# Two transformer layers on one core: expert rows of the second half on ScalarE, next norm ahead of the largest logits, values projected in its wait

**Trace summary.** The page is one execution under the profiler, slowest core; times in us unless marked ns, Lnnn a source line. Parts: engine busy times, 40 slices in busy tenths (PEclk is TensorE's granted clock), DMA queues, the critical chain, the costliest instruction groups (busy, mean ns, idle before and its releaser), DMA issues.

```text
span 1426.2 us, 26111 instructions
## 1 busy us (share of the span) xinstructions
PE 1345.0 (94%) x7590; PEld 1146.4 (80%) x7592; DVE 971.8 (68%) x2406; ACT 858.6 (60%) x2246; POOL 866.3 (61%) x1059
## 2 busy tenths in 40 slices
PE   6899999999999999999999988899999999999954
PEld 5788888888888888888888777677888888888741
DVE  6455656565656665665665667579777777877898
ACT  3565565655565666656665652576777777677641
POOL 7575575575575664664764553457766767667452
PEclk9999999999999999999999998899999999999976
DMA  4010010010010100110110010111211111111001
GB/s 127 9 60 16 1 60 16 11 47 15 22 44 7 37 29 7 37 29 7 38 36 14 24 46 8 38 45 46 67 44 37 51 45 51 44 37 51 8 1 59
DMA packets 27877, 49.01 MB, mean 34 GB/s; under 512 B 4145, under 2 KB 4401, under 8 KB 27826
## 3 DMA queue, kind: packets, MB, share of 16 engines
q1 hardware_dynamic: 27826, 48.38, 11.1%
HBM read 46.27 MB, written 2.10 MB: 34 GB/s over the span
## 4 chain that ended last, share of the span: by engine, by line
PE 80%; DVE 12%; ACT 3%; issue 2%; POOL 2%; DMA 0%; DVEq 0%; SPq 0%; ACTq 0%; POOLq 0%
PE q_bank L301 9%; PE q_bank L303 9%; PE q_bank L302 9%; PE d_bank L301 6%; PE d_bank L303 6%; PE d_bank L302 6%; PE o_bank L301 4%; PE o_bank L303 3%; PE o_bank L302 3%; PE t_bank L530 3%; PE s_bank L1062 3%; PE s_bank L301 3%; PE s_bank L303 2%; PE s_bank L302 2%; PE o_bank L342 2%
## 5 line engine op out<-in xcount | busy, mean ns | idle before, releaser
L470 POOL TENSOR_TENSOR probs<-probs,rs 128x512 f32<-128x512 f32 x128 | 133.5, 1043 | 199.6 <-DVE rs L803 199.6
L688 ACT ACTIVATE probs<-s_bank,nb,rq 128x320 f32<-128x320 f32 x256 | 156.5, 618 | 158.8 <-DVE nb L794 158.8
L301 PE MATMUL q_bank<-xT_lo,wq_hi 128*128 128x512 f32 x480 | 196.2, 409 | 6.0 <-DVE vc_lo L904 3.9
L302 PE MATMUL q_bank<-xT_hi,wq_lo 128*128 128x512 f32 x480 | 190.8, 398 | 0.0
L303 PE MATMUL q_bank<-xT_hi,wq_hi 128*128 128x512 f32 x480 | 190.6, 397 | 0.0
L317 POOL TENSOR_TENSOR rq<-rq_var,mhalf 128x8 f32<-128x8 f32 x64 | 105.6, 1650 | 96.6 <-DVE rq_var L350 96.6
L843 DVE TENSOR_TENSOR qT_lo<-q_bank,qT_hi 128x512 fp32r<-128x512 f32 x60 | 41.5, 692 | 165.1 <-ACT sq L333 165.1
L325 POOL TENSOR_TENSOR sq<-sq 128x512 f32<-128x512 f32 x64 | 82.7, 1292 | 116.8 <-ACT sq L333 116.6
L333 ACT ACTIVATE sq<-q_bank 64x512 f32<-64x512 f32 x240 | 142.3, 593 | 9.1 <-PE t_bank L342 6.0
L790 DVE TENSOR_REDUCE nmx<-s_bank 128x1 f32<-128x320 f32 x256 | 113.1, 482 | 2.6 <-PE s_bank L303 0.6
L301 PEld LDWEIGHTS q_bank<-xT_lo,wq_hi 128*128 128x128 f32 x480 | 90.7, 189 | 29.8 <-DVE vc_lo L904 6.1
(11 more groups left out here) (349 smaller groups left out, 4224.0 us busy)
## 6 DMA issues: line engine op xcount, KB each, us to landing
raw_a<-in_wq SPq DMA_DIRECT2D x64, 256.0 KB, 2.6
raw_a<-in_wkv SPq DMA_DIRECT2D x32, 256.0 KB, 2.7
raw_o<-in_wo SPq DMA_DIRECT2D x32, 256.0 KB, 2.8
raw_o<-in_wo SPq DMA_DIRECT2D x8, 512.0 KB, 3.7
raw_a<-in_wo SPq DMA_DIRECT2D x8, 512.0 KB, 3.6
xs<-in_x SPq DMA_DIRECT2D x8, 256.0 KB, 5.3
out<-xs SPq DMA_DIRECT2D x8, 256.0 KB, 2.1
fwv<-in_fw SPq DMA_DIRECT2D x4, 256.0 KB, 2.7
```

Source lines behind the costliest of these rows:

```text
L301: pe.matmul(dst, lhs[0], rhs[1], start=start, stop=False)
L302: pe.matmul(dst, lhs[1], rhs[0], start=False, stop=False)
L470: pool.tensor_tensor(p2[:, :, 0:256], p2[:, :, 0:256], r2.to_broadcast([P, 2, 256]), ALU.mult)\
L688: act.activation(probs[:, par, j, 0:320], s_bank[j % 2][:, 0:320], ACT.Exp, bias=nb[:, par, j:j + 1], scale=rq[:, head, tile:tile + 1], ac ...
```

**Old kernel.**

| | us |
|---|---|
| median of 3 runs | 1427.14 (1423.04 to 1427.5) |
| the profiled execution | 1428.01 |
| its span | 1426.2 |
| TensorE busy (share of the span) | 1345.0 (94%) |
| VectorE busy | 971.8 (68%) |
| ScalarE busy | 858.6 (60%) |
| GpSimd busy | 866.3 (61%) |

**Task.**

```python
x = x + tanh(g_xattn[0]) * attention0(layernorm(x), ctx)   # queries, keys and values of 32 / 8 / 8 heads of 128
x = x + tanh(g_ffn[0]) * experts(layernorm(x))             # below
x = x + tanh(g_xattn[1]) * attention1(layernorm(x), ctx, mask)  # keys and values from the 64 context rows alone
x = x + tanh(g_ffn[1]) * mxfp4_linear(layernorm(x))

def experts(flat):                                         # 1024 x 512, 64 experts
    scores = softmax(flat @ router_weight.T + router_bias)
    topk_w, topk_idx = top_k(scores, 8)
    w_sum = topk_w.sum(axis=-1, keepdims=True)
    w_dense = zeros((T, E)).at[arange(T)[:, None], topk_idx].add(topk_w)
    return flat * w_sum + w_dense @ expert_bias
```

**Change tried.**

- The expert rows of tiles 4 to 7 are normalised by ScalarE as scale * x + shift, with scale = rstd and shift = -mean * rstd, made by GpSimd (moe_shift), between ScalarE's copies of the transposed rows; VectorE normalises tiles 0 to 3 alone.
- GpSimd adds the own rows of tiles 2 and 3 ahead of the norm of the second half.
- In slot 4 VectorE does the first half's next norm and its low parts, and the low parts of the values, before the largest logits of the second half; ScalarE does its high parts ahead of moe_exp.
- The values of group 0 are projected in slot 4 into d_bank, after the first four transposes, and no longer in slot 6.
- The second half's next norm and transposes move from slot 0 of group 0 into slots 6 and 7 of the filling group, ahead of the last filling query; the first scores wait for three queries and no longer for four. Some PSUM banks of the transposes change.

```diff
@@ -78,6 +78,7 @@
...
+        shift = sb("shift", [P, 2, HT])
@@ -858,7 +859,7 @@
                 last = at(g, s, LAST, 7)
                 if last:
                     inverse_sum(1)
-                    moe_normalize(dve, 0)
+                    moe_normalize(dve)
                 if at(g, s, GROUPS, 1):
                     moe_largest(dve, 0)
                     moe_chosen(dve, 0)
@@ -971,12 +972,12 @@
         def attn1_pool(pool, L):
             def slot(g, s):
                 u, k, par = g * SLOTS + s, g * SLOTS + s + 4, s % 2
-                if at(g, s, -1, 2):
-                    moe_own_add(pool, 0)
                 if at(g, s, -1, 4):
                     norm_pool(pool, 2, [0])
                 if at(g, s, -1, 5):
                     moe_own_add(pool, 1)
+                if at(g, s, -1, 6):
+                    norm_pool(pool, 2, [1])
                 if 3 <= s < 7 and not filling(g):
                     piece1(pool, L, g + 1, s - 1)
                 if s in (1, 2) and not filling(g):
@@ -1005,8 +1006,6 @@
                     pool.wait_ge(L.wo_hi, g * HPG + (HPG + h + 1))
                     pool.tensor_tensor(wo_s[1][:, h, :], raw_o[:, h % 2, :], wo_s[0][:, h, :].bitcast(F32),
                                        ALU.subtract).then_inc(L.o_conv, 1)
-                if at(g, s, -1, 7):
-                    norm_pool(pool, 2, [1])
                 for i in range(WT):
                     for part in range(2):
                         if at(g, s, *W_ROUND[i][part]):
@@ -1043,15 +1042,20 @@
                         moe_router(pe, i)
                     for i in range(HT):
                         pre1_columns(pe, i)
+                    values_project(pe, L, -1, d_bank)
                     pe.wait_ge(tr_lo, NCT + TILES + HT)
                 if at(g, s, -1, 5):
                     moe_kept(pe, 1)
                 if at(g, s, -1, 6):
+                    pe.wait_ge(L.vt_lo, 1)
                     for i in range(HT, TILES):
                         moe_mix(pe, i)
+                if at(g, s, -1, 7):
+                    for i in range(HT, TILES):
+                        pre1_columns(pe, i)
                 if exists(u, UNITS):
                     if isinstance(u, int) and u == 0:
-                        pe.wait_ge(L.q_lo, 4)
+                        pe.wait_ge(L.q_lo, 3)
                     wait(pe, L.q_lo, g * 8 + (s // 4 * 4 + 2 * hp + 2))
                     wait(pe, L.kt_lo, g * 2 + (b // 2 + 1))
                     wait(pe, L.nb_ready, u - 1)
@@ -1082,13 +1086,9 @@
                         mm = three(pe, misc[:, 0:HD], [x[:, c, bp * P:(bp + 1) * P] for x in cT],
                                    [x[:, c, 0:HD] for x in wkv_s], c == 0, c == NC - 1)
                     mm.then_inc(L.kv_mm, 1)
-                if s == 6 and exists(g + 1, GROUPS):
-                    pe.wait_ge(L.a_conv, g * 6 + 8)
+                if s == 6 and exists(g + 1, GROUPS) and not filling(g):
                     pe.wait_ge(L.kt_lo, g * 2 + 3)
-                    for c in range(NC):
-                        mm = three(pe, misc[:, 0:2 * P], [x[:, c, HD:2 * HD] for x in wkv_s],
-                                   [x[:, c, :] for x in cT], c == 0, c == NC - 1)
-                    mm.then_inc(L.vt_mm, 1)
+                    values_project(pe, L, g, misc)
 
                 if exists(w, UNITS):
                     gw = g + 1 if s == 7 else g
@@ -1100,8 +1100,6 @@
                           [x[:, h, :] for x in wo_s], True, True).then_inc(L.vw_mm, 1)
 
                 if at(g, s, 0, 0):
-                    for i in range(HT, TILES):
-                        pre1_columns(pe, i)
                     pe.wait_ge(tr_lo, NCT + 2 * TILES)
                 for i in range(WT):
                     if at(g, s, *W_COLUMNS[i]):
@@ -1153,6 +1151,31 @@
...
+        def values_high(act, L, g, src):
+            act.wait_ge(L.vt_mm, g + 2)
+            wait(act, L.vw_mm, g * 8 + 8)
+            act.copy(vT[0][:, 0, :], src[:, 0:2 * P])
+            for r in range(2):
+                ins = act.copy(vT[0][:, 1, :].rearrange("p (a r n) -> p a r n", a=2, r=2)[:, :, r, :],
+                               src[:, 0:2 * P].rearrange("p (a r n) -> p a r n", a=2, r=2)[:, :, 1 - r, :])
+            ins.then_inc(L.vt_hi, 1)
+
+        def values_low(dve, L, g, src):
+            dve.wait_ge(L.vt_hi, g + 2)
+            dve.tensor_tensor(vT[1][:, 0, :], src[:, 0:2 * P], vT[0][:, 0, :].bitcast(F32), ALU.subtract)
+            for r in range(2):
+                hi, lo = [x[:, 1, :].rearrange("p (a r n) -> p a r n", a=2, r=2)[:, :, r, :] for x in vT]
+                half = src[:, 0:2 * P].rearrange("p (a r n) -> p a r n", a=2, r=2)[:, :, 1 - r, :]
+                ins = dve.tensor_tensor(lo, half, hi.bitcast(F32), ALU.subtract)
+            ins.then_inc(L.vt_lo, 1)
+
+        def values_project(pe, L, g, dst):
+            pe.wait_ge(L.a_conv, g * 6 + 8)
+            for c in range(NC):
+                mm = three(pe, dst[:, 0:2 * P], [x[:, c, HD:2 * HD] for x in wkv_s],
+                           [x[:, c, :] for x in cT], c == 0, c == NC - 1)
+            mm.then_inc(L.vt_mm, 1)
+
@@ -1165,14 +1188,18 @@
                     moe_kept_copy(act, 0)
                 if at(g, s, -1, 4):
                     for i in range(HT, TILES):
-                        moe_column_copy(act, i)
-                    moe_exp(act, 1)
+                        moe_rows_act(act, i)
+                        if i > HT:
+                            moe_column_copy(act, i - 1)
+                    moe_column_copy(act, TILES - 1)
                     for i in range(HT):
                         pre1_high(act, i)
+                    values_high(act, L, -1, d_bank)
+                    moe_exp(act, 1)
                 if at(g, s, -1, 5):
                     moe_kept_copy(act, 1)
                     moe_own_scaled(act, 1)
-                if at(g, s, 0, 0):
+                if at(g, s, -1, 7):
                     for i in range(HT, TILES):
                         pre1_high(act, i)
                 for i in range(WT):
@@ -1200,15 +1227,8 @@
...
+                if s == 6 and exists(g + 1, GROUPS) and not filling(g):
+                    values_high(act, L, g, misc)
@@ -1259,19 +1279,21 @@
                 if at(g, s, -1, 2):
                     stats(dve, 1, [1])
                     moe_own(dve, 0)
-                    moe_normalize(dve, 1)
                 if at(g, s, -1, 4):
                     moe_mixed(dve, 0)
                     stats(dve, 2, [0])
+                    pre1_columns_dve(dve, 0)
+                    values_low(dve, L, -1, d_bank)
                     moe_largest(dve, 1)
-                    pre1_columns_dve(dve, 0)
                     moe_chosen(dve, 1)
                 if at(g, s, -1, 6):
                     moe_mixed(dve, 1)
+                    stats(dve, 2, [1])
+                    for i in range(HT, TILES):
+                        pre1_normalize(dve, i)
                 if at(g, s, -1, 7):
-                    stats(dve, 2, [1])
-                if at(g, s, 0, 0):
-                    pre1_columns_dve(dve, 1)
+                    for i in range(HT, TILES):
+                        pre1_low(dve, i)
 
                 if exists(u, UNITS):
                     dve.wait_ge(L.s_low, u + 1)
@@ -1302,14 +1324,8 @@
...
+                if s == 6 and exists(g + 1, GROUPS) and not filling(g):
+                    values_low(dve, L, g, misc)
@@ -1472,15 +1488,15 @@
                     pre_low(dve, t - 2)
             stats(dve, 0, [1])
 
-        pre1_bank = [s_bank[0], s_bank[1], t_bank[0], q_bank, d_bank, t_bank[1], q_bank, d_bank]
+        pre1_bank = [s_bank[0], s_bank[1], t_bank[0], t_bank[1], d_bank, t_bank[1], q_bank, t_bank[0]]
 
         def pre1_rows(t):
             return xn1[:, t % HT, :]
 
         def pre1_columns(pe, t):
-            pe.wait_ge(xn_ready, 2 * TILES + t + 1)
+            pe.wait_ge(xn_ready, TILES + HT + t + 1)
             if t == TILES - 1:
-                pe.wait_ge(tr_lo, NCT + TILES + HT + 1)
+                pe.wait_ge(layers[1].ssq_var, 1)
             for c in range(NC):
                 mm = pe.transpose(pre1_bank[t][:, c * P:(c + 1) * P], pre1_rows(t)[:, c * P:(c + 1) * P], ident[:, :])
             mm.then_inc(tr_mm, 1)
@@ -1489,19 +1505,23 @@
...
+        def pre1_normalize(dve, t):
+            if t >= HT:
+                dve.wait_ge(tr_mm, NCT + TILES + t - HT + 1)
+            normalize(dve, 2, t, pre1_rows(t)).then_inc(xn_ready, 1)
+
+        def pre1_low(dve, t):
+            hi, lo = cols(xT, t)
+            dve.wait_ge(tr_hi, NCT + TILES + t + 1)
+            dve.tensor_tensor(lo, pre1_bank[t][:, :].rearrange("p (c n) -> p c n", c=NC), hi.bitcast(F32),
+                              ALU.subtract).then_inc(tr_lo, 1)
+
+                    pre1_normalize(dve, h * HT + i)
+                    pre1_low(dve, h * HT + i - 2)
...
@@ -1748,6 +1768,9 @@
```

(25 more changed lines are left out.)

**After the run.** About level: a run takes 0.38% less time than it did.

| | before | after |
|---|---|---|
| median, us | 1425.2 (1420.64 to 1428.49, 19 runs) | 1418.85 (1414.65 to 1424.39, 19 runs) |
| profiled execution, us | 1428.01 | 1423.81 |

After to before is 0.9962, 95% interval 0.995 to 0.9974: 5.4 us faster (3.7 to 7.1). Both profiled executions lie near the slow end of their kernel, and their spans differ by 4.2 us.

What follows compares the result with a forecast made beforehand. Between the layers TensorE was taken as the limit, held by a chain over VectorE's norms and largest logits; 7.4 us gross (1.89 + 1.40 + 1.51 + 2.62) less 5 us of new waits kept 2.5, giving 1424.5 us, range 1418.5 to 1430.

Steps and rivals of the forecast that it cites:

- gross gain of 7.4 us: TensorE between the layers: waits of 1.89, 1.40 and 2.62 us removed, plus 1.51 us for the moved values.
- 5 us of new waits: TensorE between the layers: new idling for the kept weights and for the second half's rows gives back 5 us.
- ScalarE's normalising of the second half's expert rows gives the router nothing: Router: ScalarE still waits for rstd and GpSimd's shift; start within half a us of 883.24, again 6.92 us at low clock.
- The wait of 1.89 us ahead of the next transposes goes: TensorE behind the router: the first half's mixing, statistics and rstd finish under the router, removing 1.89 us of waiting.
- the values fill the 1.40 us behind them: TensorE after the next transposes: the values, moved from 907.48 to 908.99, fill most of a 1.40 us wait.
- The wait of 2.62 us for the fourth query goes: TensorE between the layers: its 2.62 us wait for the fourth query disappears.
- The largest logits come perhaps 8 us later: VectorE: the largest logits, at 890.20 before, come behind norm, split and values, perhaps 8 us later.
- The kept weights come 1 to 2 us later than before: Behind the later largest logits: kept weights come 1 to 2 us later and TensorE idles for them.
- TensorE waits 3 to 4 us for the second half's rows: Ahead of the last filling query: rows transposed a slot sooner, TensorE waits 3 to 4 us for statistics and rstd.
- The other side: Both new waits drop the clock, a query projection and the mixing run at half speed, 1432 us; slower was given 0.14.
- same: Whole kernel: outcome that the time stays the same as before, given chance 0.5.
- faster: Whole kernel: outcome that the time is faster than before, given chance 0.36.

**Why the direction was right and the size too small.**

**Main cause.** The gain of 5.4 us (ratio 0.9962, 0.995 to 0.9974) has two parts. The one that is shown, and by its figures the larger, is no scheduling at all: the diff declares a tile for the shifts, 32 bytes in each partition, ahead of the tiles of the queries and weights, and so displaces them in on-chip memory. (This follows from the order of declaration; no run reads an address.) With this tile alone, unused, in the kernel before, the time fell by 3.1 us (ratio 0.9978, 0.9964 to 0.9992), although TensorE's idle time between the layers was not shorter in its trace, 11.1 us against 10.2. With the whole change but the tile declared last, so that all other tiles stand where they stood before, 2.0 us of the gain were left (0.9986, 0.9971 to 1.0001), which is not clear of none. The two add up to 5.1; their intervals overlap. Most of the displacement's effect lies in the query projection: the distance from one matmul's start to the next's is 233.8 to 234.0 ns in the three kernels with the old addresses and 232.2 to 232.3 in the five with the new ones. The 1440 such matmuls into their own bank times 1.65 ns make 2.4 us, an estimate, and they lie on TensorE, which hardly waits there (2.5 us of 390 in the second layer's loop before): a round of that loop, with 96 of them, took 55.53 instead of 55.67 us.

**The second part, the waits, came near the forecast by luck.** The prediction set a gross gain of 7.4 us against 5 us of new waits and kept 2.5. Its gross counts the values twice: moving 1.51 us of work into a wait of 1.40 us takes that wait away and no more, so the 1.40 and the 1.51 are not both gained. Without the 1.51 its own figures give 5.9 us gross and 0.9 net. The waits that it named came out like that: 5.91 us went (1.89, 1.40 and 2.62) and 5.11 us came (2.25 and 2.86). TensorE's idle time between the layers still fell by 2.0 us, from 10.2 to 8.2, because waits that the sum did not list gave some 1.3 us more: 1.40 us ahead of the first query projection of the second layer's group 0 became 1.04, two of 0.35 and 0.19 us between the second half's transposes went, and 1.75 us for the expert rows became 1.35. That the whole change with the tile declared last also measured 2.0 us adds little, since its interval reaches from 4.1 us faster to 0.1 slower, and in its trace the idle time was 9.1 us.

Step by step:
- *ScalarE's normalising of the second half's expert rows gives the router nothing; it starts within half a microsecond of before.* Not quite: counted from the first transposes of kept weights it started 10.6 us behind them instead of 9.75, so it lost 0.85 us; and it ran at the low clock again, 6.93 us.
- *The wait of 1.89 us ahead of the next transposes goes, and the values fill the 1.40 us behind them.* Both are gone from the trace.
- *The wait of 2.62 us for the fourth query goes.* It is gone, and the move of the second half that removes it is the part of the reordering whose gain shows in a time: alone it made the kernel 2.4 us faster (0.9983, 0.9973 to 0.9994), with a higher mean clock, 0.981 against 0.977; the change without it, new addresses and all, was 0.9994 of before (0.9981 to 1.0007).
- *The largest logits come perhaps 8 us later.* Counted as above they came 7.5 us later, 24.2 us instead of 16.7.
- *The kept weights come 1 to 2 us later than before, and TensorE idles.* It idled for 2.25 us, and they came 1.0 us later, counted as above.
- *TensorE waits 3 to 4 us for the second half's rows.* It waited 2.86 us in the changed kernel and 3.3 to 4.0 in the four other kernels that have this move.
- *The other side: both new waits drop the clock, and the time is 1432 us.* The clock did drop at both, to the lower of its two levels, 1.2 GHz, and the kernel was not slower. These windows of the changed kernel (PE, PEld, DVE, ACT, POOL busy us and instructions, granted clock, DMA share, GB/s) show 0.87 where the kept weights had been waited for and 0.66 where the rows were:

```profile
880.00:890.00 10.00, 9.93 (x47) 9.53 (x47) 2.58 (x9) 2.39 (x5) 1.27 (x2) 0.50 0.00 0
890.00:900.00 10.00, 7.60 (x41) 6.03 (x39) 7.71 (x28) 5.43 (x13) 0.38 (x1) 0.84 0.01 2
900.00:910.00 10.00, 10.00 (x32) 6.33 (x31) 5.95 (x10) 5.53 (x9) 8.37 (x7) 0.87 0.07 26
910.00:920.00 10.00, 7.14 (x41) 6.92 (x39) 7.53 (x18) 4.62 (x8) 4.14 (x4) 0.66 0.32 106
920.00:930.00 10.00, 8.96 (x49) 7.34 (x48) 5.62 (x13) 6.14 (x13) 3.68 (x5) 1.00 0.01 2
```

Before, the windows from 920 to 940 us were at 0.66 and 0.83; after, they are at 1.00:

```profile
920.00:930.00 10.00, 7.77 (x32) 6.21 (x33) 5.62 (x13) 4.07 (x9) 3.33 (x4) 0.66 0.00 0
930.00:940.00 10.00, 9.58 (x46) 7.75 (x45) 5.19 (x16) 4.42 (x11) 3.25 (x4) 0.83 0.01 2
```

The low clock only changed its place: 23.9 us of it in this stretch in both profiled executions.

**The step that failed** is a term that the sum didn't have: the new tile, which the prediction does not mention and so put at nothing. Alone it measured 3.1 us. So "same" was given the best chance, 0.5, and "faster" 0.36, and 5.4 us were measured where 2.5 were forecast; the time of 1418.85 us lies at the lower edge of the range. The values counted twice did not show in the net, because waits that were not listed shrank by about as much.

**What stays open.** Which of the displaced tiles matters, and by what mechanism, was not tried; the operands of the matmuls that became faster are the activations, which are declared ahead of the new tile and did not move, and the query weights, which did. What the order of norm and logits and the place of the values are worth alone is not settled: undone singly, in the changed kernel, they left ratios that are 2.4 and 2.9 us above its own, with intervals that meet it (0.9967 to 0.999 and 0.9967 to 0.9997). Both moved the waits as expected, but both ran at a lower mean clock, 0.976 and 0.975 against 0.978, and compared at equal clock, as worked out at the end, neither differs from the changed kernel.

**What to carry to other kernels.**

When a diff adds, removes or resizes a tile of on-chip memory, everything declared behind it can move; run the old program with that declaration alone before the gain is put down to the schedule. Compare a long loop that the diff doesn't touch in both traces: here a round that went from 55.67 to 55.53 us told of it. And where the clock falls between stages, sum the waits and not the length of the stretch, since the same instructions ran it with 23.9 us at the low clock in one profile and 20.5 in another.

**What the runs showed of the hardware.**

A displacement by 32 bytes in each partition changed the distance of dense 128x512 matmuls by 0.7%, 233.9 to 232.2 ns; those of the first layer's output projection, 128x512 too, stayed within 0.5 ns of their means (231.6 ns before and 231.8 after for one of the three). It did not only quicken. Of the first layer's three 128x256 matmuls of key and value weights and activations (into d_bank), that of wkv_lo with xT_hi went from 120.6 to 120.8 ns in the three kernels with the old addresses to 118.4 to 118.6 in the five with the new ones, and that of wkv_hi with xT_hi from 118.0 to between 120.2 and 121.3.

The same instructions do not always get the same clock. In twelve executions of the kernel that has only the unused tile more than the kernel before, the mean granted clock was 0.973 to 0.983. It has the instructions of the kernel before, but in its profile the router ran mostly at the full clock, and the wait behind it grew from 1.89 to 2.19 us, since the rows were then not ready:

```profile
881.01 3.88 PE L1825 MATMUL q_bank<-qf,xf 128*128 128x64 f32 x32
887.09 1.11 PE L1486 MATMUL s_bank<-ident,xn 128*128 128x128 f32 x8 [2.19 <-DVE xn L1402]
```

The Trainium skill, "TensorE: Matmul & The Clock Gate", Part 1, says that the window by which the clock is set runs freely and isn't reset by a kernel's start; the two lengths of the router, 6.92 and 3.88 us, are in keeping with that, but do not prove it. The times go with the clock: a least-squares line with one slope through the 149 executions whose mean granted clock is listed (58 of before, 19 of after, 12 of each variant) falls by 0.68 us for each 0.001 of clock, and leaves a scatter of 1.35 us. By that line, at a clock of 0.977, the tile alone is 2.7 us below before and the changed kernel 4.4 (each within 0.9 at two standard errors), the changed kernel with the tile at the end 0.9, and the change without the second half's move 1.3; with the values put back, or the largest logits first, it is 4.1 and 4.2 below, level with the changed kernel; the second half's move alone is level with before, so that its 2.4 us came with its higher clock, 0.981 in the mean against 0.977. This is no clean separation, since a wait that the program causes can itself lower the clock, and a low clock during a wait costs nothing.
